# Zero fillers, loads in pieces, an int32 ternary and a relative bias with alternating heads in a Perceiver layer

## The edit

The fillers that run on the tensor engine in waits become f16 products of zeros (96 x 96), five for each f32 filler of before, and they also stand between the source blocks of the first two products, which now run by source block as the pieces of xWq and xWkT land. The vector file is loaded ahead of them. W1T is loaded ahead of the weights of the self-attention, and its magnitudes are summed ahead of the xWv product. The 1/sigma of the keys is widened on VectorE and turned. The ternary weights are rounded by a conversion to int32 and clipped, on VectorE or with the rounding on ScalarE. The table product is laid out with the heads alternating, stored in two halves on two queues and read back in rows of all heads. Output biases come in through a product with a selector, the bias of v is added in the copies behind the context's turns, and the column halves of the residuals and of the output become 384 and 128. The diff is cut to its core.

```diff
-    PARTS = (slice(0, D // 2), slice(D // 2, D))
-    NSGN = 5
+    PARTS = (slice(0, 3 * D // 4), slice(3 * D // 4, D))
     HALF = P // 4
-    WIN = HALF + L
-    PITCH = HP * WIN + HALF
+    WIN = 2 * L
+    PITCH = HP * (WIN + L)
     WP = KD * F // 4
+    PIECES = ((0, HC), (HC, HC // 2), (HC + HC // 2, HC // 2))
...
+        zeros_h = sb("zeros_h", [P, 96], F16)
...
+        wint = [v.bitcast(I32) for v in w1raw + w2raw]
...
+        gs = [view(wk_area, half * HP * WIN, [P, WIN, HP]) for half in range(2)]
+        rsk = [view(wk_area, (H * WIN) + half * HP * L, [P, L, HP]) for half in range(2)]
...
+        def skew_store(eng, half):
+
+            eng.wait_ge(s["gs_taken_v"], half + 1)
+            eng.wait_ge(s["gs_taken_a"], half + 1)
+            for v in range(2):
+                rows = slice(v * L, (v + 1) * L)
+                dst = bass.AP(tensor=skew[half].tensor, offset=v * L * (PITCH - HP), ap=[[PITCH, L], [1, HP * WIN]])
+                eng.dma_start(dst, gs[half][rows].rearrange("p b h -> p (b h)")).then_inc(skew_stored[half], 16)
+
+        def skew_load(eng, half):
+
+            src = bass.AP(tensor=skew[half].tensor, offset=(L - 1) * HP, ap=[[PITCH - HP, P], [1, L * HP]])
+            eng.wait_ge(skew_stored[half], 2 * 16)
+            eng.dma_start(rsk[half].rearrange("p l h -> p (l h)"), src).then_inc(skew_loaded[half], 16)
 
...
-            weight(xwq, "xWq", "xwq_loaded")
             sp.dma_start(vec[:, :], A["vec"]).then_inc(s["vec_loaded"], 16)
-            weight(xwkT, "xWkT", "xwk_loaded")
+            for c in range(KD):
+                sp.dma_start(xwq[:, c, :], A["xWq"][c * P:(c + 1) * P, :]).then_inc(xwq_loaded[c], 16)
+            for c in range(KE):
+                sp.dma_start(xwkT[:, c, :], A["xWkT"][c * P:(c + 1) * P, :]).then_inc(xwk_loaded[c], 16)
             for g in GROUPS:
                 context(g)
-            sp.dma_start(xbo[:, :], A["xbo"].partition_broadcast(P)).then_inc(s["bo_loaded"], 16)
+            sp.wait_ge(s["rows_zeroed"], 1)
+            for o in range(2):
+                sp.dma_start(brow[o * HALF:o * HALF + 1, :], A["brow"][o:o + 1, :]).then_inc(s["bo_loaded"], 16)
...
+            for i in range(4):
+                sp.wait_ge(s["chunk_scored"], (1, 2, 2, NCH)[i])
+                src = A["W1T"].rearrange("(c p) f -> p c f", p=P)[:, :, i * (F // 4):(i + 1) * (F // 4)]
+                sp.dma_start(w1raw[i], src).then_inc(w1_loaded[i], 16)
...
-            for i in range(4):
-                if i in (0, 3):
-                    sp.wait_ge(s["chunk_scored"], NCH if i else NCH - 2)
-                src = A["W1T"].rearrange("(c p) f -> p c f", p=P)[:, :, i * (F // 4):(i + 1) * (F // 4)]
-                sp.dma_start(w1raw[i], src).then_inc(w1_loaded[i], 16)
...
             sp.wait_ge(s["weighted"], NCH)
             for i in range(4):
+                if i == 3:
+                    skew_store(sp, 0)
+                    for half in range(2):
+                        skew_load(sp, half)
+                    weight(awo[:, :, :], "aWo", "awo_loaded")
                 src = A["W2T"].rearrange("(c p) f -> p c f", p=P)[:, i * (KF // 4):(i + 1) * (KF // 4), :]
                 sp.dma_start(w2raw[i], src).then_inc(w2_loaded[i], 16)
-            weight(awo[:, :, :], "aWo", "awo_loaded")
...
-            def signs(i):
+            def rounds(i, h):
 
                 act.wait_ge(s["thr_ready"], i // 4 + 1)
-                if i >= NSGN:
-                    act.wait_ge(s["ternary_done"], 2 * (i - NSGN + 1))
-                act.activation(sgn[i % NSGN], (w1raw + w2raw)[i].rearrange("p a b -> p (a b)"), ACT.Sign, bias=thr[:, i // 4:i // 4 + 1],
-                               scale=1.0).then_inc(s["sign_done"], 1)
-
+                sl = slice(2 * h, 2 * h + 2)
+                act.activation(wint[i][:, sl, :], (w1raw + w2raw)[i][:, sl, :], ACT.Identity, bias=0.0,
+                               scale=winv[:, i // 4:i // 4 + 1]).then_inc(s["round_done"], 1)
+
+            for i in range(3):
+                magnitudes(i)
+            magnitudes(3, (0,))
             act.wait_ge(s["c_turned"], 2)
             act.activation(cT[:, 1, :], tb[1][:, 0:P], ACT.Identity, bias=col("xattn_ln2_b", 1), scale=col("xattn_ln2_g", 1)).then_inc(s["c_taken"], 1)
-            magnitudes(0, (0,))
+            magnitudes(3, (1,))
             act.wait_ge(s["xv_ps"], 3)
             act.activation(qT[:, 3, :], hbank[2][:, 0:P], ACT.Identity, bias=col("xattn_bv", 3), scale=1.0).then_inc(s["xv_taken3"], 1)
-            magnitudes(0, (1,))
-            magnitudes(1)
-            magnitudes(2)
-            magnitudes(3)
...
             def keep_warm(bank, n):
 
-                for i in range(n):
-                    pe.matmul(bank[:, 0:P], ident_f[:, :], ones_f[:, :], start=True, stop=True)
+                for i in range(5 * n):
+                    pe.matmul(bank[0:96, 0:96], zeros_h[:, :], zeros_h[:, :], start=True, stop=True)
 
             pe.wait_ge(s["ident_ready"], 1)
-            keep_warm(tb[0], 12)
+            pe.wait_ge(s["consts_ready"], 3)
+            pe.wait_ge(s["warmed"], 1)
+            keep_warm(tb[0], 10)
...
+            def project_by_source(dsts, w, kk, src, loaded, done, final=None):
+
+                first = {id(bank): m for m, (bank, _) in reversed(list(enumerate(dsts)))}
+                last = {id(bank): m for m, (bank, _) in enumerate(dsts)}
+                for c in range(kk):
+                    pe.wait_ge(loaded[c], 16)
+                    if final is not None and c == kk - 1:
+                        pe.wait_ge(s[final], 1)
+                    for m, (bank, at) in enumerate(dsts):
+                        ins = pe.matmul(bank[:, at:at + P], w[:, c, m * P:(m + 1) * P], src[:, c, :],
+                                        start=(c == 0 and first[id(bank)] == m), stop=(c == kk - 1 and last[id(bank)] == m))
+                        if c == kk - 1 and m in done:
+                            ins.then_inc(s[done[m]], 1)
+                    if c < kk - 1:
+                        keep_warm(tb[0], 1)
+
             def turn_keys(first, n):
...
-                    for u in range(2):
-                        x = 2 * (j % 2) + u
-                        ins = pe.matmul(u_ps[u * L:(u + 1) * L, at:at + m], krs[0:m, j // 2, x:x + 1].to_broadcast([m, L]), ident_f[0:m, 0:m],
-                                        start=True, stop=True)
+                    ins = pe.transpose((u_ps, hbank[0])[n // (NCH - 1)][:, at:at + m], spread_krs(j)[0:m, :], ident_f[0:m, 0:m])
                 ins.then_inc(s["rstd_spread"], 1)
...
-            project(((hbank[0], 2), (hbank[1], 1), (hbank[3], 1)), xwq, KD, yT, "xq_ps")
-            pe.wait_ge(s["xwk_loaded"], 16)
+            project_by_source(((hbank[0], 0), (hbank[0], P), (hbank[1], 0), (hbank[3], 0)), xwq, KD, yT, xwq_loaded, {1: "xq_ps", 2: "xq_ps", 3: "xq_ps"})
             pe.wait_ge(s["xq_taken"], KE - 1)
-            pe.wait_ge(s["xq_taken3"], 1)
-            project(((hbank[2], KC),), xwkT, KE, qT, "a_ps")
+            project_by_source(((hbank[2], 0), (hbank[2], P), (hbank[2], 2 * P)), xwkT, KE, qT, xwk_loaded, {2: "a_ps"}, final="xq_taken3")
...
-                if part is x1:
-                    keep_warm(u_ps, 7)
-            keep_warm(u_ps, 3)
+            def bias_first(banks, i):
+
+                pe.wait_ge(s["bo_loaded"], 32)
+                pe.wait_ge(s["selector_ready"], 2)
+                for bank, sl in banks:
+                    pe.matmul(bank, sel[:, :], brow[:, i * D + sl.start:i * D + sl.stop], start=True, stop=False)
+
+            xo_banks = (hbank[0][:, 0:384], hbank[3][:, 0:P])
+            ao_banks = (u_ps[:, 0:384], hbank[3][:, 0:P])
+            bias_first(list(zip(xo_banks, PARTS)), 0)
...
+            for cs in range(2):
+                pe.wait_ge(s["yT_taken"], cs + 1)
+                for m in range(2):
+                    for c in (2 * cs, 2 * cs + 1):
+                        ins = pe.matmul((tb[2], hbank[1])[m][:, 0:P], awq[:, c, m * P:(m + 1) * P], yT[:, c, :],
+                                        start=(c == 0), stop=(c == KD - 1))
+            ins.then_inc(s["q_ps"], 1)
...
-                    at = c % 2 * WIN
-                    for qd in range(P // HALF):
-                        first = HALF * (1 - qd % 2)
+                    pe.wait_ge(s["q_taken_v"], 1)
+                    pe.wait_ge(s["q_taken"], (1, 1, 2, 3)[c])
+                    for v in range(2):
                         for h in range(HC):
-                            ins = pe.matmul(hbank[h][qd * HALF:(qd + 1) * HALF, at:at + WIN],
-                                            qT[h * DH:(h + 1) * DH, c, qd * HALF:(qd + 1) * HALF],
-                                            relT[h * DH:(h + 1) * DH, first:first + WIN], start=True, stop=True)
+                            dst = hbank[h][v * L:(v + 1) * L, 0:2 * WIN].rearrange("p (b c) -> p c b", c=2)[:, c % 2]
```

(130 more changed lines are left out.)

397 lines of the change are left out of this document (186 added, 211 removed).

## What the kernel has to compute

```python
x = x + cross_attention(layernorm(x), ctx)       # x (16, 64, 512), ctx (16, 1601, 384), one head
x = x + self_attention(layernorm(x))             # 16 heads of 32, scores + q . rel_emb[i - j], softmax
x = x + ffn(layernorm(x))                        # 512 -> 2048 -> 512, exact gelu

# cross_attention: q = ln(x) @ Wq + bq; k, v = ln(ctx) @ Wk + bk, ln(ctx) @ Wv + bv; softmax(q k / sqrt(512)) @ v @ Wo + bo
# self_attention: attn / (attn.sum() + 1e-8) behind the softmax; ctx @ Wo + bo
# ffn: both weights made ternary, clip(round(w / mean(|w|)), -1, 1), ahead of the products
```

## Where the time went without the edit

| what | value |
| --- | --- |
| time, median of 3 runs | 132.32 us (131.82 to 139.38) |
| the profiled execution's own time | 131.37 us |
| its span, slowest core | 129.7 us |
| busy PE, PEld, DVE, ACT, POOL | 109.1, 85.0, 72.6, 69.3, 13.9 us |
| chain that ended last | PE 62%, DMA 18%, ACT 9%, DVE 5% |
| HBM read, written | 22.97 MB, 1.05 MB |

### Profiler output for the unedited kernel

How to read it: one execution, slowest core, us unless ns; L and a number is a source line. 1 busy time by engine, 2 the same in 40 slices (tenths; PEclk the granted TensorE clock), 3 DMA queues, 4 the chain that set the end, 5 groups by cost and what they waited for, 6 DMA issues and landing times.

```text
span 129.7 us, 2596 instructions; the slowest of 8 cores (126.0 to 129.7 us)
## 1 busy us (share of the span) xinstructions
PE 109.1 (84%) x1052; PEld 85.0 (66%) x1052; DVE 72.6 (56%) x173; ACT 69.3 (53%) x148; POOL 13.9 (11%) x20
## 2 busy tenths in 40 slices
PE   5975989999999999999993796940898993899991
PEld 5865979646387543369982795930555782899880
DVE  0402081999944282522263371807459797999952
ACT  4002206953617611004499859999355997769600
POOL 2100003245351000000005000000000001600000
PEclk9998699999999999999999869999559999689999
DMA  4999999999999999999999981223430000000002
GB/s 99 137 313 310 297 341 331 289 281 282 339 248 346 279 222 349 336 274 313 296 276 376 291 279 46 36 87 103 107 81 0 0 5 0 3 0 5 0 0 81
DMA packets 15535, 24.17 MB, mean 186 GB/s; under 512 B 2850, under 2 KB 7204, under 8 KB 15524
## 3 DMA queue, kind: packets, MB, share of 16 engines
q1 hardware_dynamic: 15524, 24.02, 62.8%
HBM read 22.97 MB, written 1.05 MB: 185 GB/s over the span
## 4 chain that ended last, share of the span: by engine, by line
PE 62%; DMA 18%; ACT 9%; DVE 5%; issue 3%; SPq 1%; POOL 0%; ACTq 0%
DMA skew<-wk_area 8%; PE s_ps L503 8%; PE s_ps L539 7%; PE s_ps L800 7%; DMA vec<-in_vec 7%; PE t_ps L531 6%; ACT junk L407 6%; PE t_ps L503 5%; PE t_ps L620 5%; DMA wk_area<-skew 3%; PE s_ps L809 3%; PE t_ps L809 3%; PE t_ps L513 2%; PE t_ps L554 2%; PE s_ps L620 2%
## 5 line engine op out<-in xcount | busy, mean ns | idle before, releaser
L513 PE MATMUL t_ps<-ones_f,ident_f 128*128 128x128 f32 x90 | 13.7, 305 | 1.5 <-POOL ident_f L304 1.5
L351 ACT COPY xt_area<-t_ps 128x384 f32<-128x384 f32 (+1 forms) x26 | 10.8, 477 | 5.6 <-PE t_ps L531 5.6
L513 PEld LDWEIGHTS t_ps<-ones_f,ident_f 128*128 128x128 f32 x90 | 12.6, 218 | 1.7 <-POOL ident_f L304 1.5
L860 DVE BATCH_NORM_STATS2 kst<-raw_area 128x6 f32<-128x384 f32 (+1 forms) x26 | 12.6, 545 | 0.0
L531 PEld LDWEIGHTS t_ps<-ident_f,raw_area 128*128 128x128 f32 (+1 forms) x78 | 8.2, 141 | 5.5 <-issue 5.3
L531 PE MATMUL t_ps<-ident_f,raw_area 128*128 128x128 f32 (+1 forms) x78 | 10.8, 276 | 0.4 <-ACT xt_area L351 0.3
L910 DVE SCALAR_TENSOR_TENSOR w1t<-xt_area,small,pb_area 128x1024 f16<-128x1024 f32 x6 | 7.4, 1281 | 5.6 <-ACT pb_area L415 5.6
L539 PE MATMUL s_ps<-xt_area,a_sb 128*64 128x512 f32 (+1 forms) x48 | 10.1, 516 | 0.2 <-ACT xt_area L351 0.2
L318 POOL TENSOR_TENSOR krs<-kve,minus_half 128x4 f32<-128x4 f32 (+1 forms) x7 | 6.8, 965 | 25.7 <-DVE kve L866 25.7
L310 POOL TENSOR_TENSOR small<-small,minus_half 128x1 f32<-128x1 f32 x3 | 1.7, 557 | 70.5 <-DVE small L836 66.7
L800 PE MATMUL s_ps<-awv,w1t 128*128 128x128 f16 x128 | 8.7, 240 | 0.3 <-ACT awv L476 0.3
(11 more groups left out here) (171 smaller groups left out, 198.3 us busy)
## 6 DMA issues: line engine op xcount, KB each, us to landing
raw_area<-in_ctx SPq DMA_DIRECT2D x12, 384.0 KB, 10.9
xt_area<-in_W1T SPq DMA_DIRECT2D x4, 1024.0 KB, 16.7
raw_area<-in_W2T SPq DMA_DIRECT2D x4, 1024.0 KB, 13.9
wk_area<-in_xWq SPq DMA_DIRECT2D x1, 1024.0 KB, 8.8
xwo<-in_xWo SPq DMA_DIRECT2D x1, 1024.0 KB, 15.4
awq<-in_aWq SPq DMA_DIRECT2D x1, 1024.0 KB, 17.1
awk<-in_aWk SPq DMA_DIRECT2D x1, 1024.0 KB, 16.3
awv<-in_aWv SPq DMA_DIRECT2D x1, 1024.0 KB, 17.3
```

The lines of the kernel that those rows point to most:

```text
L351: act.copy(xT[j // CH][:, u, :, at:at + m], tb[i % 3][:, 0:KC * P].rearrange("p (c k) -> p c k", c=KC)[:, :, 0:m]).then_inc(s["key_taken"], 1)
L513: pe.matmul(bank[:, 0:P], ident_f[:, :], ones_f[:, :], start=True, stop=True)
L860: dve.bn_stats(kst[0:m, g, k, :], raw[0:m, u, j, 0:DC]).then_inc(s["key_stats"], 1)
```

## A guess before measuring

The prediction took the kernel as a chain of stages, with the change acting at the joints and the skew the largest wait: 132.3 - 5 - 3 - 7 - 0.5 = 116.8 us; predicted 117 us, between 112 and 123.

## Measured

The edit saved 11.3% of the run time.

The changed kernel took 117.12 us (median, 116.66 to 117.71) against 132.07 us of the kernel before in the same comparison: a ratio of 0.887, 95% interval 0.879 to 0.896. The profiled execution has a span of 114.9 us on its slowest core (129.7 before). Within one execution the cores differ here: those with a lower mean granted clock take longer, and the slowest sets the time.

What follows compares the result with a forecast made beforehand.

Steps and rivals of the forecast that it cites:

- The start: First two products: vector file first, products by source block under their loads, last quarter left, second about 1 us shorter; 5 us.
- A filler and W1's magnitudes: After the weighted sum: 1.56 us filler block leaves the chain, 8.4 us weight sums run early under W1T's loads; 3 us.
- The skew: Store of 10.94 us, queued behind W2T and aWo, and load of 4.16 us may take 7 us together; 7 us gained.
- The last part: Feed-forward part: its products stay, uneven halves save about 0.5 us.
- The way to the other side: Zero fillers fail to hold the clock and int32 ternary holds up the vector engine: 135 us; slower given 0.05.

## Looking back

### Why the forecast of 117 us came out, though four of its terms were off

The main cause: the change took waits off the chain of work that ends last, above all the skew (the store and reload of the relative bias) and the magnitudes of W1. With only the skew's stores and loads put back behind the last weight loads, in the new layout, the kernel took 122.47 us, 5.4 us more than the 117.12 of the changed kernel. With only W1T and its magnitudes put back behind the self-attention's weights it took 123.24 us (6.1 more), and with only the old start, the vector file behind the whole of xWq, 119.53 us (2.4 more). Together that is 13.9 of the 15.0 us that the change gained, but the three are no division of it, since each wait put back also lowers the granted clock of the products behind it. Between cores at a mean clock of 1.00 the magnitudes of W1 cost 4.2 us (a span of 117.4 us against 113.2) and the skew behind the loads 3.9 (117.1 against 113.2, with that wait filled by products of zeros), while the old start costs nothing that shows (111.9 to 113.4 us against 111.8 to 113.2). The rest goes with the lower clock of the cores that set the time. The other parts of the change have no run of their own.

The forecast summed 5 us at the start, 3 us for a filler and the magnitudes of W1, 7 us for the skew and 0.5 us in the last part, and came to 116.8 us. By the chains of the slowest cores these stretches gained 3.8 (1.0 of it in the stage of the keys behind the start), 3.6, 5.1 and 0.1 us, and a stretch that the sum left out gained 2.6. That the sum held so closely was luck: misses of both signs met.

- **The start, 5 us: mis-sized.** By the chains the copies behind the second product end 2.8 us earlier (18.41 against 21.23) and the weighted sum 3.8 us. The step that failed: only the last quarter of the first product was to be left behind its load. In fact it starts when the layer norm is done, at 8.40 us, and then runs through, 4.24 us with its fillers; the pieces are not what it waits for. The second product, counted 1 us shorter, takes 3.83 us from 13.60 to 17.43 us instead of 2.93, as it has 0.66 us of fillers between its source blocks. With the vector file back behind xWq and the products by output block, a core that did not wait for the file ended its copies at 17.86 us, as early as a core of the changed kernel (18.00); the slowest core waited for it, ran the first product at the lower clock (5.45 us in place of 3.82) and ended them at 20.95. The load order is the gain, not the order of the products.
- **A filler and W1's magnitudes, 3 us: right in size by the chains.** The stretches from the weighted sum to the query product gained 1.1 + 2.5 = 3.6 us. The price of undoing it was not foreseen: with the magnitudes late again, the query product starts 2.1 us later, but the ternary steps behind the threshold then stand ahead of the copies of the table product on VectorE, which end 4.8 us later.
- **The skew, 7 us: the largest wait was found, but its cause was misread and the gain is smaller.** The forecast took the 10.94 us of store as time in the queue behind W2T and aWo. In the kernel before the last of these loads had landed at 80.4 us, ahead of that store at 81.96, and a quarter of the DMA engines' time was busy while it ran (a share of 0.25 from 82 to 88 us, at 67 GB/s). The store was slow by itself: the first half took 8.73 us on a core with next to no loads beside it and 8.49 on one with loads in full flow at its start. In the new layout, in four pieces, a piece takes 3.4 to 3.6 us in the median on a core at the full clock. The order in the queue came to matter because the changed kernel stores 11 us earlier, at 69 us, while the loads still run; there it is worth 5.4 us. How much the layout is worth alone no run shows. Products with the values end 15.2 us earlier where they began 10.0 us earlier at the table's copies: 5.1 us. New costs ate the rest. ScalarE, which also issues the second half's store on its own queue (71.95 to 73.08 us), works on W2's magnitudes from 76.87 to 81.61 us on the slowest core, so that the exponential waits for it; on another core its input was ready at 79.99 us and it started at 81.14. And the add reads the bias with the heads alternating, 1.09 us in place of 0.69, twice.
- **The last part, 0.5 us: two errors of opposite sign.** From the values to the feed-forward products 1.4 us were lost, with the granted clock of the slowest core at 0.68 and 0.75 from 82 to 94 us; on another core, at 1.00, the last quarter of W2T lands at 88.73 us, and the products for the threshold wait for its magnitudes until 91.14. From there to the end 1.5 us were gained, nearly all of it by the clock: the 128 products of the first feed-forward weight took 7.3 us busy instead of 8.7, where the clock is 1.00 now and was 0.81 before from 112 to 118 us. The uneven halves, for which the 0.5 us were counted, show no saving: the second weight's products took 4.1 + 4.1 us before, and in the same halves of 384 and 128, in the changed kernel with f32 fillers, whose trace has a record of all of them, 5.9 + 2.4.
- **The stretch not in the sum: 2.6 us.** Of these, 1.5 are the query product, which runs at the higher level. Before, the same product followed a wait for the magnitudes: 24 products in the trace take 4.39 us, at a clock of 0.78 from 70 to 76 us; now the same 24 take 2.88 us at 1.00. Here a wait that left the chain was paid back twice.
- **The way to the other side: did not come.** The fillers do hold the clock: with all of them left out the kernel took 122.85 us. But the f32 fillers of before in the same places gave 116.96 us, so the fillers' kind explains none of the gain. The ternary by int32 costs 744 + 695 ns for a half quarter where the old step took 1281 ns, far from two passes of it. In the feed-forward part its steps do stand on the chain of the slowest core, with the splitting of the activations, on VectorE from 102.5 to 110.2 us, but the tensor engine was busy for 14.07 of the 14.20 us of that part, so little waits for them.

The lower clock is shown best inside one execution. In the kernel without fillers one core took 113.2 us at a mean clock of 0.985 and another 121.1 us at 0.930, with the same program. With the skew put back, the tensor engine was idle from 80 to 84 us on one core, and the clock stood at 0.50, its lower level of 1.2 GHz, from 84 to 96 us: of the 6.45 us by which the feed-forward products came later there, 4.7 were the wait and 1.7 came behind it. The Trainium skill, TensorE: Matmul & The Clock Gate, What's actually happening, says that the clock is gated by how busy the array has been of late, and is halved after idling; this trace agrees, with 0.50 behind that wait. An attempt to hold the clock there with 5.15 us of fillers gave 122.57 us: on the core whose trace was followed the wait outlasted them by 2.9 us, and seven of the eight cores had a mean clock of 0.96 to 0.97. What the clock alone is worth in the whole gain therefore stays open.

The queue's part, in the changed kernel's layout: on one queue behind the last loads the slowest piece of the store took 9.33 us, and ahead of them, with its second half on another queue, a piece took 3.4 and 3.6 us in the median on the two queues. The Trainium skill, DMA: Bandwidth & Descriptors, Queues, rings and completion order, says that each of the engines consumes a ring's descriptors in order; these two numbers agree.

### What to carry to other kernels

When a transfer on the chain is slow, look first at what the DMA engines do meanwhile. If they are full, as behind the last loads here, issue it ahead of the bulk loads; if they are mostly idle, as with the old store at a share of 0.25, the order in the queue is not the cause, and its shape is the next thing to look at. Price a wait by the products behind it as well: here the tensor engine came out of an idle stretch of 5.8 us at its lower clock, and the slowest of all cores sets the time. Before splitting a product to follow its loads, see in the chain whether it waits for the load at all.

### What the runs showed that was not expected

- Reading one operand of the add with a step of 8 elements (32 bytes) took 1093 ns for 128x512 f32 where the contiguous one took 692 ns. The Trainium skill, SBUF — State Buffer, Door 1: The DMA port swizzle, says that on-chip memory is read in lines of 16 bytes and that each access which crosses to a new line pays; the two durations agree with it.
- Products of zeros, f16 and 96 x 96, hold the granted clock as well as f32 products of 128 x 128: 117.12 and 116.96 us.
- Without fillers the same program on the eight cores came out between 113.2 and 121.1 us in one execution, with the mean clock between 0.985 and 0.926. Which core falls to the lower level differs from execution to execution.
